# Two attention stages: loops over head groups written out, products for the row maximum placed by a new table, a bank turn for the maximum's rows, bias and first Exps by bank

### What is the reference?

```python
    # layer 0: 16 heads of width 16, a relative-position bias
    q = shape(query_states @ wq, T); k = shape(key_value_states @ wk, S); v = shape(key_value_states @ wv, S)
    scores = jnp.einsum('bhtd,bhsd->bhts', q, k) + bias
    weights = jax.nn.softmax(scores, axis=-1)
    attn = jnp.einsum('bhts,bhsd->bhtd', weights, v)
    ...
    # layer 1: the same shape, a mask in place of the bias
    energy = jnp.einsum('bhqd,bhkd->bhqk', Q, K) / np.sqrt(HEAD_DIM).astype(np.float32)
    energy = jnp.where(mask == 0, jnp.float32(-1e+20), energy)
    attention = jax.nn.softmax(energy, axis=-1)
    x = jnp.einsum('bhqk,bhkd->bhqd', attention, V)
```

### What does the change do?

The loops over groups on PE, DVE and ACT are gone: all eight steps are written out with constants for addresses and waits (`at_count`). `PER_PAIR` is replaced by `UNITS_AT`, which says for each pair how many units stand before the first score tile, between the two, and after the second: pairs 1 to 12 now take 5 and 4 in turn, pairs 13 to 15 take 2, 4 and 1, and pair 0 takes 3. The rows product moves to the start of pair 14, and takes a turn of its own among the three banks (`bank_turn`): the two units after it wait for one unit later than before, and the third waits for ACT's copy. ACT copies the rows before the Exp of tile 30 instead of after it, and copies the step's output after the Exp of tile 1 instead of tile 0. In pair 15 the next step's score tiles come first and both value products last. DVE adds the bias bank by bank (six instructions instead of three), and ACT takes the first three Exps of a step in layer 0 bank by bank as well. DVE's order is now written pair by pair, with the three bias additions of a step placed in pairs 15, 15 and 0.

```diff
-PER_PAIR = (5, 4, 4, 4, 4, 4, 4, 4, 4, 4, 4, 4, 5, 2, 4, 4)
+STEPS = 2 * NG
+UNITS_AT = ((1, 1, 1),) + ((1, 2, 2), (1, 1, 2)) * 6 + ((1, 0, 1), (1, 1, 2), (0, 0, 1))
 OWN = 13
-LEAD = sum(PER_PAIR[OWN:])
-BIAS_AT = (LEAD - 4, LEAD - 2, LEAD)
+ROWS_AT = 14
+LEAD = sum(map(sum, UNITS_AT[OWN:]))
+DONE = sum(map(sum, UNITS_AT[OWN:ROWS_AT]))
+def units_at(k, j, part):
+    first = sum(map(sum, UNITS_AT[OWN if j >= OWN else 0:j])) + sum(UNITS_AT[j][:part])
+    first, k = (first, k + 2) if j >= OWN else (first + LEAD, k + 1)
+    return [(k, first + m) for m in range(UNITS_AT[j][part] if k < STEPS else 0)]
+def rows_before(k):
+    return min(UNITS * (k + 1) + DONE, UNITS * STEPS)
+def bank_turn(n):
+    return n + max(0, n - DONE) // UNITS
...
+        def unit_bank(k, u):
+            return UBANK[bank_turn(UNITS * k + u) % 3]
+        def rows_bank(k):
+            return UBANK[(rows_before(k) + k) % 3]
...
-            e.wait_ge(sem("at_seen"), at_step(L, g, b, UNITS, u + 1 + again))
-            if u == after_rows:
-                e.wait_ge(sem("at_qrows"), at_step(L, g, b, 2))
+            since = (n - DONE) % UNITS if n >= UNITS + DONE else UNITS
+            if since == 2:
+                e.wait_ge(sem("at_qrows"), at_count(L, k - 1, 2, 2))
+            else:
+                e.wait_ge(sem("at_seen"), at_count(L, k, UNITS, u + 1 + (since < 2)))
...
-        def at_pe_step(e, L, cur, nxt, after):
+        def at_pe_step(e, L, k):
-            for j in range(NT // 2 - 1):
+            for j in range(NT // 2):
+                if j == ROWS_AT and k + 1 < STEPS:
+                    at_pe_rows(e, L, k + 1)
                 for part in range(2):
-                    at_pe_scores(e, L, *cur, 2 * j + 2 + part)
-                    at_pe_units(e, L, j, part, nxt, after)
-                if nxt and j == NT // 2 - 2:
-                    at_pe_rows(e, L, *nxt, after)
+                    at_pe_units(e, L, k, j, part)
+                    if j < NT // 2 - 1:
+                        at_pe_scores(e, L, k, 2 * j + 2 + part)
+                    elif k + 1 < STEPS:
+                        at_pe_scores(e, L, k + 1, part)
+                at_pe_units(e, L, k, j, 2)
                 for part in range(2):
-                    at_pe_values(e, L, *cur, 2 * j + part)
-            at_pe_values(e, L, *cur, NT - 2)
-            if nxt:
-                for part in range(2):
-                    at_pe_scores(e, L, *nxt, part)
-                    at_pe_units(e, L, NT // 2 - 1, part, nxt, after)
-            at_pe_values(e, L, *cur, NT - 1)
+                    at_pe_values(e, L, k, 2 * j + part)
...
-            e.tensor_tensor(ps, ps, bias_cols[:, :, o:o + T - t0][:, :, ::-1], ALU.add).then_inc(sem("at_biased"), 1)
+            for half in range(2):
+                ps = PS[:, 2 * (i % 2) + half, :].rearrange("p (h t) -> p h t", t=T)[:, :, t0:T]
+                e.tensor_tensor(ps, ps, bias_cols[:, 2 * half:2 * half + 2, o:o + T - t0][:, :, ::-1], ALU.add)\
+                    .then_inc(sem("at_biased"), 1)
...
+        def at_dve_step(e, L, k):
+            for j in range(NT // 2):
+                if j == OWN and k + 1 < STEPS:
+                    at_dve_top(e, L, k + 1)
+                for part in range(2):
+                    at_dve_units(e, L, k, j, part)
+                    if L == 0 and j == 0 and part == 0:
+                        at_dve_bias(e, k, 2)
+                    if L == 0 and j == NT // 2 - 1 and k + 1 < STEPS:
+                        at_dve_bias(e, k + 1, part)
+                at_dve_units(e, L, k, j, 2)
...
-        def at_act_step(e, L, cur, nxt, before):
+        def at_act_step(e, L, k):
             for i in range(NT):
+                if i == NT - 2 and k + 1 < STEPS:
+                    at_act_rows(e, L, k + 1)
...
+                if L == 0 and i < 3:
+                    for half in range(2):
+                        e.wait_ge(sem("at_biased"), at_count(0, k, 6, 2 * i + half + 1))
+                        m = e.activation(probs(i)[:, half * 512:half * 512 + 512], PS[:, 2 * (i % 2) + half, :], ACT.Exp)
...
-                if i == 0 and before:
-                    at_act_out(e, L, *before)
+                if i == 1 and k:
+                    at_act_out(e, L, k - 1)
-                if i == NT - 2 and nxt:
-                    at_act_rows(e, L, *nxt)
...
-            with e.Fori(0, NG - 1) as g:
-                at_pe_step(e, L, ((g, 0), 0), ((g, 0), 1), ((g, 1), 0))
-                at_pe_step(e, L, ((g, 0), 1), ((g, 1), 0), ((g, 1), 1))
+            for k in range(STEPS):
+                at_pe_step(e, L, k)
```

204 lines of the change are left out of this document (95 added, 109 removed).

### What did one profiled run look like?

How to read it: one execution, slowest core, us unless ns; L and a number is a source line. 1 busy time by engine, 2 the same in 40 slices (tenths; PEclk the granted TensorE clock), 3 DMA queues, 4 the chain that set the end, 5 groups by cost and what they waited for, 6 DMA issues and landing times.

```text
span 1508.2 us, 31326 instructions
## 1 busy us (share of the span) xinstructions
PE 1308.3 (87%) x8952; PEld 662.6 (44%) x8952; DVE 1004.5 (67%) x2252; ACT 930.0 (62%) x1179; POOL 203.3 (13%) x183
## 2 busy tenths in 40 slices
PE   7679899898898999779998639999899899998855
PEld 4446444443443444535555411444444444443532
DVE  4227788786777881269999439667667667773256
ACT  2227666565565668156775190889789798899404
POOL 1212100000000000029997040000000000000000
PEclk9889899998999999899999765899999999999976
DMA  4998765444444401106776865143334243400000
GB/s 155 218 267 265 219 162 107 87 106 89 86 101 95 84 16 59 63 1 217 254 253 219 215 95 111 30 87 72 70 62 87 59 87 59 86 2 22 1 0 14
DMA packets 100722, 161.50 MB, mean 107 GB/s; under 512 B 8496, under 2 KB 57136, under 8 KB 100064
## 3 DMA queue, kind: packets, MB, share of 16 engines
q1 hardware_dynamic: 99088, 158.13, 42.5%
q10 hardware_dynamic: 1488, 1.42, 0.4%
HBM read 114.34 MB, written 45.18 MB: 106 GB/s over the span
## 4 chain that ended last, share of the span: by engine, by line
PE 62%; DVE 14%; issue 12%; ACT 5%; DMA 3%; DVEq 1%; POOL 1%; SPq 1%; ACTq 0%; POOLq 0%
PE PS L476 16%; PE PS L521 15%; PE PS L509 14%; PE PS L501 4%; PE PS L255 3%; PE PS L264 2%; ACT Pz L632 2%; DMA Pz<-in_ctxT 2%; DVE Vz L1003 1%; DVE OT L1011 1%; DVE Kz L1003 1%; DVE mx L568 1%; PE PS L763 1%; PE PS L793 1%; PE PS L757 1%
## 5 line engine op out<-in xcount | busy, mean ns | idle before, releaser
L632 ACT ACTIVATE Pz<-PS 128x1024 f32<-128x1024 f32 x512 | 509.8, 1018 | 179.7 <-PE PS L509 150.4
L476 PE MATMUL PS<-Kz,Qz 96*128 96x512 bf16 x1024 | 367.7, 409 | 57.4 <-issue 22.8
L571 DVE CUSTOM_DVE_ANT_0 Pz<-PS,Tz 128x512 bf16<-128x512 f32 x512 | 323.2, 687 | 137.1 <-PE PS L476 129.0
L509 PE MATMUL PS<-Qz,Kz 99*128 (+1 forms) x2048 | 325.7, 280 | 10.6 <-issue 5.8
L568 DVE TENSOR_REDUCE mx<-PS 128x1 f32<-128x512 f32 x448 | 283.3, 684 | 60.5 <-PE PS L476 60.3
L521 PE MATMUL PS<-Pz,Vz 128*17 128x256 f32 x4096 | 283.4, 394 | 0.0
L509 PEld LDWEIGHTS PS<-Qz,Kz 99*128 99x128 bf16 x2048 | 190.5, 99 | 167.8 <-issue 65.0
L476 PEld LDWEIGHTS PS<-Kz,Qz 96*128 (+1 forms) x1024 | 101.8, 100 | 199.1 <-issue 129.0
L521 PEld LDWEIGHTS PS<-Pz,Vz 128*17 128x17 f32 x4096 | 102.3, 98 | 109.7 <-issue 46.9
L636 ACT ACTIVATE PS<-Tz 128x512 f32<-128x512 bf16 x240 | 144.3, 601 | 7.6
L501 PE MATMUL PS<-Tz,identb 128*128 128x512 bf16 x272 | 106.9, 393 | 18.6 <-ACT Pz L632 9.2
(11 more groups left out here) (217 smaller groups left out, 1229.2 us busy)
## 6 DMA issues: line engine op xcount, KB each, us to landing
k_parts<-Pz SPq DMA_DIRECT2D x192, 128.0 KB
Kz<-k_parts SPq DMA_DIRECT2D x64, 384.0 KB, 4.8
v_ones<-Pz SPq DMA_DIRECT2D x32, 544.0 KB, 4.8
Vz<-v_ones SPq DMA_DIRECT2D x64, 272.0 KB, 6.0
Pz<-in_ctxT SPq DMA_DIRECT2D x32, 512.0 KB, 5.9
Kz<-k_parts SPq DMA_DIRECT2D x64, 256.0 KB, 5.5
Kz<-k_parts SPq DMA_DIRECT2D x64, 128.0 KB, 5.8
Kz<-in_mask_pieces SPq DMA_DIRECT2D x16, 512.0 KB, 5.8
```

The lines of the kernel that those rows point to most:

```text
L476: m = e.matmul(PS[:, bank, :], Qz[0:ROWS, bass.ds(at_group(g, 4 * R, hh * R + b * T + tt * 128), 128)], Kz[b][0:ROWS, hh, c * CH:c * CH + ...
L509: m = e.matmul(PS[:, bank, o:o + T], Kz[b][0:KROWS, hh, i * 128:i * 128 + 128], q, start=(L == 0), stop=True, skip_group_check=True)
L571: e.tensor_tensor_reduce(junk[:, u % 3, :], ps, masks[:, tt, c * CH:c * CH + CH], 1.0, LOWEST, ALU.add, ALU.max, to).then_inc(sem("at_seen ...
L632: e.activation(probs(i), PS[:, 2 * (i % 2):2 * (i % 2) + 2, :].rearrange("p a n -> p (a n)"), ACT.Exp)\
```

### What were the times without the change?

| | |
|---|---|
| median of 3 runs | 1507.0 us (1504.39 to 1511.26) |
| the profiled execution's own time | 1510.09 us |
| its span, first to last instruction | 1508.2 us, 31326 instructions |
| mean granted TensorE clock | 0.912 of full |
| busy: PE, DVE, ACT, POOL | 87%, 67%, 62%, 13% of the span |
| layer 0's attention, first Exp of step 0 to first Exp of step 7 | 184.14 to 572.98 us |
| layer 1's attention, the same | 944.55 to 1359.43 us |

### Faster or slower?

Run time went down by 6.3%.

The changed kernel takes 1414.0 us (median, 1413.5 to 1415.1), the kernel before 1507.5 us in the runs beside it. The ratio is 0.937, 95% interval 0.936 to 0.939. The profiled span fell from 1508.2 to 1411.7 us, by 96.5 us. The prediction was 1425 us with a range of 1398 to 1458, so 82 us were forecast.

What follows compares the result with a forecast made beforehand. It took the kernel as bound by the attentions' steps, lengthened by PE and DVE waits at loop jumps, with PE setting layer 0's pairs. Savings of 44.3 (layer 0) and 37.8 (layer 1), 82 us, gave 1507 to 1425 us, range 1398 to 1458.

Steps and rivals of the forecast that it cites:

- A pair in layer 0: Pairs 2 to 12 of a layer 0 step: two pairs with nine units take 5.98 us, 2.99 each.
- The turn in layer 0: From the rows product at pair 14's start to the end of pair 1: 12.6 us, third unit losing 0.5.
- The clock: Layer 0 step: some 2 us of PE waits in the turn bring 3% at half speed and after-effect, 1.4 us.
- its 49.3: Layer 0 step in us: 32.9 + 2.4 + 12.6 = 47.9, plus 1.4 for the clock.
- Layer 1: Seven steps of the second attention: 56.5 + 5 x 53.6 + 52.6 = 377.1 us against 414.9, saved 37.8.
- Outside the steps: No saving counted outside the seven steps of each layer; each layer's last step stays as it is.
- Rival A: Only the loops count and the new placing gives nothing, as DVE cannot take a fifth unit: 1456 us, chance 0.14.
- C: Written-out code outruns its instruction fetch, with waits at packet ends: slower, 1580 us, chance 0.05.
- D: Gaps at the loop turns are not the jumps but perhaps load waits, and stay: 1461 us, chance 0.05.
- B: The turn vanishes too, ACT's and DVE's chains running wholly under PE's work: 1395 us, chance 0.08.
- the forecast's own signs: Profile after: steps 1 to 5 at 48 to 51 and 53 to 55 us, no "issue" gap over 1 us.
- the two rules on jumps: Compare-and-branch at 108 ns, giving near 1456 us, or DMA wait for an unloaded page; forecast took the second.

Runs made afterwards that it cites:

- no bank turn: Changed kernel with the maximum's rows product taking the next unit's bank, so that this unit waits for ACT's copy: 1442.5 us.
- copy later: Changed kernel with ACT's copy of the maximum's rows put back behind the Exp of tile 30: 1436.4 us.
- the loops alone: Kernel before with the attention loops of PE, DVE and ACT written out, old unit placing, banks and splits kept: 1449.1 us.
- the shared copy: Changed kernel with the copy of the maximum's rows split, one half on ACT and one on DVE: 1408.8 us, once more 1406.3 us.
- PE alone: Kernel before with only PE's loops written out, DVE and ACT still jumping: 1474.3 us.
- DVE alone: Kernel before with only DVE's loops written out, PE and ACT still jumping: 1487.5 us.
- second series: Changed kernel unchanged, run once more on the same chip as the shared copy: 1415.0 us.
- the short loop: Changed kernel with a three-turn loop over one semaphore increment on DVE in steps 2 and 4 of both attentions: 1415.4 us.

### Why was the prediction right, and where its terms were off?

**The sign and the size.** 82 us were forecast, 94 came by the medians (96.5 by the spans). The mechanism is shown: the jumps and the register instructions by three runs, the placing by four others that put one part back each. The total is nearer than its terms: 11 us were missed in layer 0 and 8 outside, and 5 too many forecast in layer 1, which by luck hides a part of the others.

**A pair in layer 0** was to take 2.99 us: 2.998 over ten pairs, and DVE's nine reduces nearly without a break. Right to a hundredth, fifth unit's wait included.

**The turn in layer 0** was put at 12.6 us: 12.25. The rows product does not wait, the third unit waits for ACT (it starts 0.57 us behind the first of four scores that take 0.44, so 0.13 late, where 0.5 was forecast; in layer 1 it is 0.6), and the second Exp of the step ends 3.9 us after the next scores begin (277.75 to 281.60, the four half Exps standing in one row; 4.1 forecast).

**The clock** is the term that failed: 1.4 us for "3% of the step at half speed, and its after-effect" in each step. Steps 1 to 6 have no stretch at half clock. The inference was that a turn with some 2 us of waits would have steps at 0.97, as those before. But the turn holds single waits of at most 0.4 us on PE by the profile, some 1 us by the starts, and no fall came. The length of one wait does not settle when it comes: single waits of 1.38 us (no bank turn, layer 0) and 1.54 us (copy later, layer 1) passed without it at six turns each, 1.69 us brought it at four turns of six and 2.46 us at five of six; yet with the loops alone it came at two turns of six behind three waits of 0.5 to 0.7 us each, and stayed away at the other four with the same waits. So what decides a fall stays open. Of the 2.0 us by which each of steps 1 to 5 came out below its 49.3, 1.4 are this term, 0.35 the turn and 0.2 the pairs 2 to 13 (35.1 us against 35.3); step 0 was 0.8 and step 6 0.3 below. That makes the 10.9 us between 344.5 and 333.6. The price itself was right where the fall came (1.4 us with the loops alone). One reading that it rested on was too narrow: of the four steps of the kernel before in which PE jumps, step 4 of layer 1 had a clock of 0.97 and not of 0.89 to 0.92.

**Layer 1** came out longer than forecast, at 379.7 us against 377.1: a step 54.1 and not 53.6 (a pair 3.398 and not 3.38, and in the turn the third unit waits 0.6 us for the copy), step 6 53.6 and not 52.6, step 0 shorter, 55.2 and not 56.5. (Step 0 of the kernel before was read as 61.8 us, from the early boundary; between first Exps it is 59.75.) That the copy's wait makes the step longer is borne out by the shared copy, with 53.5 us. The saving, 33.0 against 37.8, is lower by 2.2 us more because the stretch before was set out on early boundaries (414.9 in place of 412.7).

**Outside the steps** nothing was counted; 8.2 us came. 2.4 lie ahead of the first Exp. Of the 4.9 in the middle, 1.2 lie in the last step of layer 0, which the prediction took to stay as it is: 34.8 to 35.0 us from first to last Exp in the four profiles with the old order of the work (before, loops alone, PE alone, DVE alone), 33.7 in the changed kernel. Another 2.5 lie in layer 1's own start, from PE's first unit to the first Exp: 47.1 to 47.5 us in those four, 44.9 in the changed kernel and its second series, 45.9 without the bank turn. These two are the new order's. The rest is open, since the middle moves by as much between runs (369.1 and 370.0 us in the two profiles of the changed kernel, and 373.5 in that with the short loop).

So 82 was 11 low in layer 0, 5 high in layer 1, and lacked 8 outside. Rival A, the loops alone, was put at 1456 and measured at 1449: the same clock term, a step of 50.9 and not 52.4 us in three of steps 1 to 5. Its claim, that the placing is worth nothing, is refuted. C fell: PE's longest gap in steps 1 to 5 is 0.4 us in layer 0 and 0.6 in layer 1, with a cause for each, and the row went down, not up:

```profile
q8 instruction: 67, 1.10, 0.3%
```

D fell with the loops' run. B was right in part: by the profile PE is idle for only 0.4 us of a step in layer 0. But its starts still show the waits for the half Exps, and its size was wrong: a step is 47.3 us where B had 45.8, and layer 1 is 379.7 and not 369. Of the forecast's own signs, all but two came to within a few hundredths or tenths of a microsecond: the steps of layer 0 lie under its 48 to 51 us, and the third unit's wait in layer 0 under its half microsecond.

Each of the two rules on jumps has a case of its own. The short loop's 0.20 us from branch to next instruction is about twice the 108 ns that the Trainium skill ("Advanced Engine Details and Errata", Control Flow Timing) states for a compare-and-branch, and here the measured figure is the one to use. The dear jumps behave as the Trainium skill ("Runtime: NRT & Kernel Launch", Instruction fetch mechanics) has it for code that is not loaded, in that they come with long bodies only. That a fetch is what the engine waits for there, no run here shows directly.

### What carries over to other kernels?

A loop whose body runs into hundreds of instructions can cost several microseconds at each turn, on each engine by itself (3.3 to 3.9 us on DVE, 3.3 to 4.8 on PE here), and the engines behind it wait in their turn; look for idle time put to nothing at the place where the loop jumps, and price it engine by engine by writing out one at a time. Where two engines share a chain, take work out of the places where the second one is busy with something else, even if that makes the full places longer, and give what it waits for a buffer of its own: the whole new order was worth 35 us, and 4 to 7 with either the table or the bank left out of it. Do not carry a fall of the granted clock over from the old kernel's turns to the new one's: among turns with the same waits it came at some and not at others, so put a chance on it and read it from the profile after.
